# Joining the stages between a recurrence and an attention into one block, with part of the first batch's key norms in it

**Profiler page.** How to read it: one execution, slowest core, us unless ns; L and a number is a source line. 1 busy time by engine, 2 the same in 40 slices (tenths; PEclk the granted TensorE clock), 3 DMA queues, 4 the chain that set the end, 5 groups by cost and what they waited for, 6 DMA issues and landing times. The chain is left out here.

```text
span 2702.8 us, 43253 instructions
## 1 busy us (share of the span) xinstructions
PE 2546.6 (94%) x13772; PEld 1809.8 (67%) x13772; DVE 1696.0 (63%) x3289; ACT 1335.3 (49%) x2172; POOL 954.6 (35%) x569
## 2 busy tenths in 40 slices
PE   8779999999999999999999989869999999999898
PEld 8757777777777777777777768643554544544676
DVE  5766665665666656666666569876767667674422
ACT  0045445544554545544554446514555565656554
POOL 1025555555555555555545522221221212211111
PEclk6589999999999999999999979878999999999899
DMA  3020000000000000000000000023332323311000
GB/s 96 1 91 1 23 23 23 11 12 23 22 15 8 22 23 22 0 23 22 23 0 11 1 1 1 0 52 121 78 79 53 88 56 75 85 46 33 1 3 9
DMA packets 24814, 86.42 MB, mean 32 GB/s; under 512 B 8233, under 2 KB 10726, under 8 KB 24070
## 3 DMA queue, kind: packets, MB, share of 16 engines
q1 hardware_dynamic: 24250, 84.98, 12.0%
q10 hardware_dynamic: 432, 0.07, 0.0%
HBM read 48.61 MB, written 0.82 MB: 18 GB/s over the span
## 5 line engine op out<-in xcount | busy, mean ns | idle before, releaser
L794 POOL TENSOR_TENSOR acc<-acc,p 120x800 f32<-120x800 f32 (+1 forms) x320 | 607.9, 1900 | 536.0 <-ACT p L732 527.6
L645 PE MATMUL pvb<-p,ctxN 120*128 120x400 f32 (+1 forms) x1536 | 580.4, 499 | 4.1 <-DVE oraw L884 3.1
L871 DVE TENSOR_TENSOR p<-ring,krs 120x800 f32<-120x800 f32 (+1 forms) x384 | 378.8, 988 | 267.8 <-PE ring L635 236.9
L711 ACT ACTIVATE sq<-knb 121x512 f32<-121x512 f32 (+1 forms) x372 | 222.4, 598 | 548.9 <-PE knb L567 330.6
L1963 ACT ACTIVATE c_p<-c_ring 120x400 f32<-120x400 f32 (+1 forms) x768 | 344.7, 501 | 270.3 <-PE c_ring L1885 270.3
L732 ACT ACTIVATE p<-p,bias 120x800 f32<-120x800 f32 (+1 forms) x384 | 367.0, 958 | 151.6 <-DVE p L871 150.1
L645 PEld LDWEIGHTS pvb<-p,ctxN 120*128 120x128 f32 (+1 forms) x1536 | 288.2, 189 | 148.8 <-issue 3.8
L2075 DVE TENSOR_REDUCE c_mx<-c_aux 128x1 f32<-128x480 f32 (+3 forms) x624 | 358.4, 649 | 3.8 <-PE c_aux L1867 0.9
L633 PE MATMUL ring<-qp_high,ctx_high 128*120 128x400 f32 (+1 forms) x768 | 337.3, 439 | 8.9 <-DVE p L871 8.9
L1885 PE MATMUL c_ring<-c_qstack,c_kstack 97*120 97x400 f32 (+1 forms) x768 | 250.7, 407 | 23.8 <-ACT c_p L1963 16.3
L635 PE MATMUL ring<-qp_high,ctx_low 128*120 128x400 f32 (+1 forms) x768 | 265.5, 346 | 0.0
(11 more groups left out here) (266 smaller groups left out, 3919.7 us busy)
## 6 DMA issues: line engine op xcount, KB each, us to landing
c_kstack<-c_khigh SPq DMA_DIRECT2D x128, 180.5 KB, 3.8
ctx_in<-in_ctxT SPq DMA_DIRECT2D x16, 722.0 KB, 4.1
c_ctxT<-in_ctxT SPq DMA_DIRECT2D x16, 722.0 KB, 4.1
c_kstack<-c_klow SPq DMA_DIRECT2D x64, 180.5 KB, 3.7
ctxN<-in_ctxN SPq DMA_DIRECT2D x16, 720.0 KB
w_up<-in_w_up SPq DMA_DIRECT2D x2, 2048.0 KB
w_down<-in_w_down SPq DMA_DIRECT2D x1, 2048.0 KB
w_down<-in_w_down SPq DMA_DIRECT2D x1, 1024.0 KB
```

What stands on the lines that cost most here:

```text
L645: t = pe.matmul(pvb[:, a, 0:4 * L], ctxN[u][0:rows(c), c, :], p[s % 4][0:rows(c), a * 4 * L:(a + 1) * 4 * L], start=(c == 0), stop=(c == C ...
L794: pool.tensor_tensor(acc[half][0:r, :], acc[half][0:r, :], p[s % 4][0:r, :], ALU.add).then_inc(s_acc, 1)
L871: dve.tensor_tensor(p[s % 4][0:r, :].rearrange("p (a h l) -> p a h l", a=2, h=4), ring[0:r, 2 * (i % 2):2 * (i % 2) + 2, 0:4 * L].rearrang ...
```

**Timings so far.**

| | before |
|---|---|
| time, median of 3 | 2705.58 us |
| profiled execution: time, span | 2704.73 us, 2702.8 us |
| busy: PE, DVE, ACT, POOL | 94%, 63%, 49%, 35% |
| mean granted TensorE clock | 0.95 |

**Reference program.**

```python
_, ys = jax.lax.scan(step, h0, (x_t_first, z_t_first))      # 100 steps
y = jnp.moveaxis(ys, 0, 1)
y = (y - mean) * jax.lax.rsqrt(var + EPS) * ln_w + ln_b
return jnp.einsum('bld,ed->ble', y, Wo) + bo                # added to x, then normalized
...
kh = (kv @ Wk).reshape(b, s, HEADS, HEAD_DIM).transpose(0, 2, 1, 3)
...
var = jnp.mean(jnp.square(x), axis=-1, keepdims=True)       # for keys: per context row and head
return x * jax.lax.rsqrt(var + EPS) * w
...
scores = jnp.einsum('bhld,bhsd->bhls', qh, kh) * (1.0 / np.sqrt(HEAD_DIM))
```

**Modification.** One block, `opening`, takes the place of the five. It works in four groups of four batches and holds eight of the first batch's 24 key-norm units. For these, ScalarE squares 64 columns at a time and sums each head itself with `accum_out`, eight instructions to a unit; VectorE's sum falls away. The copies to the high parts of context and weights move into the recurrence, and their subtractions on GpSimd to the start of the new block. The copies of `wvo` move from VectorE to ScalarE. The semaphores of the two mixture blocks become one shared set, which the later attention's SyncE queue clears (30 `sem_clear`) ahead of its loads.

```diff
-def recurrence(nc, k, x_steps, hidden, pairs):
+def recurrence(nc, k, x_steps, hidden, pairs, parts):
...
@@ -238,6 +239,9 @@
                 act.wait_ge(s_z, g + 1)
                 act.activation(z[:, g * TG:(g + 1) * TG, :].rearrange("p t b -> p (t b)"),
                                zp[:, g, 0:TG * B], ACT.Sigmoid, bias=k["bg"][:, 0:1]).then_inc(s_gate, 1)
+            act.wait_ge(s_load, 16 * len(pairs))
+            for whole, high, low in parts:
+                act.activation(high, whole, ACT.Copy).then_inc(s_high, 1)
...
-def hidden_to_tokens(nc, k, hidden, y):
+def opening(nc, k, hidden, y, x, xT, wkT, wvT, wo, wkq, wvo, parts, kss):
...
+            def turn_hidden(g):
+                if g >= 2:
+                    pe.wait_ge(s_y, g - 1)
+                for a in range(4):
+                    t = pe.transpose(hid[0:L, g % 2, a * D:(a + 1) * D], hidden[:, :, 4 * g + a], k["ident"][:, :])
+                t.then_inc(s_hid, 1)
+            def turn(v, g):
+                if v:
+                    pe.wait_ge(s_evac[0], GROUPS)
+                if g >= 2:
+                    pe.wait_ge(s_evac[v], g - 1)
+                for a in range(4):
+                    pe.wait_ge(s_norm[v], 4 * g + a + 1)
+                    t = pe.transpose(turned[:, g % 2, a * L:(a + 1) * L], what[v][:, 4 * g + a, :],
+                                     k["ident"][0:L, 0:L])
+                t.then_inc(s_turn[v], 1)
+            def project(g):
+                pe.wait_ge(s_evac[0], g + 1)
+                if g >= 2:
+                    pe.wait_ge(s_add, g - 1)
+                for a in range(4):
+                    b = 4 * g + a
+                    t = pe.matmul(prod[0:L, g % 2, a * D:(a + 1) * D], yT[:, b * L:(b + 1) * L], k["woT0"][:, :],
+                                  start=True, stop=True)
+                t.then_inc(s_prod, 1)
...
+            def key_norm(s):
+                c = s // 2
+                if s == 0:
+                    pe.wait_ge(s_low, 2)
+                    pe.wait_ge(s_y, GROUPS)
+                if s >= 2:
+                    pe.wait_ge(s_square, s - 1)
+                at, heads = slice(off(c), off(c) + rows(c)), slice(512 * (s % 2), 512 * (s % 2) + 512)
+                dst = hid[0:rows(c), s % 2, :]
+                (_, ctx_high, ctx_low), (_, wk_high, wk_low) = parts
+                pe.matmul(dst, ctx_high[:, at], wk_high[:, heads], start=True, stop=False)
+                pe.matmul(dst, ctx_high[:, at], wk_low[:, heads], start=False, stop=False)
+                pe.matmul(dst, ctx_low[:, at], wk_high[:, heads], start=False, stop=True).then_inc(s_key, 1)
+            for g in range(GROUPS):
+                turn_hidden(g)
+            fold(0)
+            turn(0, 0)
+            key_norm(0)
+            project(0)
+            turn(0, 1)
+            key_norm(1)
+            project(1)
+            turn(0, 2)
+            key_norm(2)
+            project(2)
+            turn(0, 3)
+            key_norm(3)
+            project(3)
+            fold(1)
+            for g in range(GROUPS):
+                turn(1, g)
+                key_norm(4 + g)
+                if g < 2:
+                    fold(g + 2)
+        @block.scalar
+        def _(act):
+            def root(v, g):
+                act.wait_ge(s_stat[v], 8 * (g + 1))
+                act.activation(sd[v][:, 4 * g:4 * g + 4], mv[v][:, 4 * g:4 * g + 4, 1], ACT.Sqrt,
+                               bias=k["eps"][0:L, 0:1]).then_inc(s_sd[v], 1)
+            def evacuate(v, g):
+                act.wait_ge(s_turn[v], g + 1)
+                src, dst = turned[:, g % 2, 0:N], outT[v][:, g * N:(g + 1) * N]
+                if v:
+                    act.activation(dst, src, ACT.Copy).then_inc(s_evac[v], 1)
+                else:
+                    act.activation(dst, src, ACT.Identity, bias=k["ln_b"][:, 0:1],
+                                   scale=k["ln_w"][:, 0:1]).then_inc(s_evac[v], 1)
+            def folded(r):
+                act.wait_ge(s_wvo, r + 1)
+                for j in range(2):
+                    act.activation(wvo[:, 4 * r + j:4 * r + j + 3:2, :],
+                                   wprod[:, j, 0:2 * D].rearrange("p (a d) -> p a d", a=2), ACT.Copy).then_inc(s_wout, 1)
+            def sum_squares(s):
+                r, c = rows(s // 2), s // 2
+                act.wait_ge(s_key, s + 1)
+                if s >= 2:
+                    act.wait_ge(s_square, s - 1)
+                for h in range(8):
+                    t = act.activation(squares[0:r, s % 2, 64 * h:64 * h + 64], hid[0:r, s % 2, 64 * h:64 * h + 64], ACT.Square,
+                                       accum_out=kss[0:r, c, 8 * (s % 2) + h:8 * (s % 2) + h + 1])
+                t.then_inc(s_square, 1)
+            for g in range(GROUPS):
+                root(0, g)
+            folded(0)
+            act.wait_ge(s_kss, 1)
+            evacuate(0, 0)
+            sum_squares(0)
+            evacuate(0, 1)
+            sum_squares(1)
+            evacuate(0, 2)
+            root(1, 0)
+            sum_squares(2)
+            evacuate(0, 3)
+            root(1, 1)
+            sum_squares(3)
+            folded(1)
+            root(1, 2)
+            evacuate(1, 0)
+            sum_squares(4)
+            folded(2)
+            root(1, 3)
+            evacuate(1, 1)
+            sum_squares(5)
+            folded(3)
+            evacuate(1, 2)
+            sum_squares(6)
+            evacuate(1, 3)
+            sum_squares(7)
+        @block.gpsimd
+        def _(pool):
+            for whole, high, low in parts:
+                pool.tensor_tensor(low, whole, high.bitcast(F32), ALU.subtract).then_inc(s_low, 1)
...
+            def statistics(v, g):
+                for a in range(4):
+                    dve.bn_stats(stats[v][:, 4 * g + a, :], what[v][:, 4 * g + a, :]).then_inc(s_stat[v], 1)
+                for a in range(4):
+                    dve.wait_ge(s_stat[v], 8 * g + a + 1)
+                    dve.bn_aggr(mv[v][:, 4 * g + a, :], stats[v][:, 4 * g + a, :]).then_inc(s_stat[v], 1)
+            def take_hidden(g):
+                dve.wait_ge(s_hid, g + 1)
                 dve.tensor_copy(y[:, 4 * g:4 * g + 4, :].rearrange("l b d -> l (b d)"),
-                                turned[0:L, g, :]).then_inc(s_evac, 1)
+                                hid[0:L, g % 2, :]).then_inc(s_y, 1)
+                dve.wait_ge(s_y, g + 1)
+                statistics(0, g)
+            def normalize(v, g):
+                dve.wait_ge(s_sd[v], g + 1)
+                dve.reciprocal(rstd[v][:, 4 * g:4 * g + 4], sd[v][:, 4 * g:4 * g + 4]).then_inc(s_rstd[v], 1)
+                dve.wait_ge(s_rstd[v], g + 1)
+                for b in range(4 * g, 4 * g + 4):
+                    dve.tensor_scalar(what[v][:, b, :], what[v][:, b, :], mv[v][:, b, 0:1], rstd[v][:, b:b + 1],
+                                      ALU.subtract, ALU.mult).then_inc(s_norm[v], 1)
+            def add(g):
+                xg = x[:, 4 * g:4 * g + 4, :]
+                dve.tensor_tensor(xg, xg, k["bo0_row"][:, :].unsqueeze(1).to_broadcast([L, 4, D]),
+                                  ALU.add).then_inc(s_bias, 1)
+                dve.wait_ge(s_prod, g + 1)
+                dve.wait_ge(s_bias, g + 1)
+                flat = xg.rearrange("l b d -> l (b d)")
+                dve.tensor_tensor(flat, flat, prod[0:L, g % 2, :], ALU.add).then_inc(s_add, 1)
+                dve.wait_ge(s_add, g + 1)
+                statistics(1, g)
...
+            normalize(0, 0)
+            normalize(0, 1)
+            normalize(0, 2)
+            add(0)
+            normalize(0, 3)
+            add(1)
+            normalize(1, 0)
+            add(2)
+            normalize(1, 1)
+            add(3)
+            normalize(1, 2)
+            normalize(1, 3)
+            constants()
...
-def fold_weights(nc, k, wkT, wvT, wo, wkq, wvo, parts):
...
@@ -506,11 +680,18 @@
-        before = [("q", QUERIES), ("q", QUERIES + 1)] + [("k", s) for s in range(8)] + [("t", TURNS), ("t", TURNS + 1)]
-        for s in range(8, NS):
+        DONE = 8
+        def with_done(j, s):
+            return 1 + DONE if isinstance(j, int) and j == 0 and s == DONE else 1
+        before = [("q", QUERIES), ("q", QUERIES + 1)] + [("k", s) for s in range(DONE, DONE + 8)]
+        before += [("t", TURNS), ("t", TURNS + 1)]
+        for s in range(DONE + 8, NS):
             before.append(("k", s))
-            if s in (10, 12, 14, 16):
-                before.append(("a", ABSORBS + (s - 10) // 2))
+            if s % 2:
+                before.append(("a", ABSORBS + (s - DONE - 9) // 2))
...
-                pe.matmul(dst, ctx_low[u][:, at], wk_high[:, heads], start=False, stop=True).then_inc(s_kn, 1)
+                pe.matmul(dst, ctx_low[u][:, at], wk_high[:, heads], start=False, stop=True).then_inc(s_kn, with_done(j, s))
...
             take_bias(0, 0)
             for what, i in before:
@@ -932,9 +1112,9 @@
```

(163 more changed lines are left out.)

2 lines of the change are left out of this document (removed).

**Estimate beforehand.** The stretch from recurrence to first score bounds later work, with ScalarE the new block's likely limit. 8 us saved in the start-up, 2 (block) and 1 (clears) given back: 5 us net, 2700.5 us; predicted 2700.0 us, range 2692 to 2708.

**Effect.** The kernel now needs 0.56% less time.

| | before | after |
|---|---|---|
| time, median of 7 | 2705.58 us (2700.4 to 2711.2) | 2692.61 us (2689.19 to 2696.56) |
| ratio, 95% interval | | 0.9944 (0.9932 to 0.9957) |
| profiled execution: time, span | 2704.73, 2702.8 us | 2690.65, 2688.9 us |
| recurrence's last step begins | 101.66 | 101.77 |
| attention's first copy begins | 145.65 | 135.40 |

The change makes the kernel about 13 us faster by the medians (the interval of the ratio is 12 to 18 us), where 5.6 were forecast; 2692.61 us is inside the stated range, at its lower end. In the profiled executions the span falls by 13.9 us. The first score comes 16.9 us earlier and the second attention still 17.1 us earlier; 3.2 us are given back behind that.

A forecast was written before the change was run, and what follows sets the result against it.

The forecast's parts named there:

- The forecast's sum: Whole kernel: 8 us saved in the attention's start-up, 2 and 1 us given back, 5 us net, 2700.5 us.
- the cost of the short squares: New block, ScalarE: 0.35 to 0.4 us per short accumulating square, 3 us a unit, 24 us in all.
- the block's limit: New block: ScalarE likely limits it, ending about 46 us after the recurrence, 2 us later than the five blocks.
- this way down: Short accumulating square on ScalarE costs 0.25 us, below the root: the kernel takes 2692 us; no separate chance given.
- the start-up: From 161.63 us to the first score: 17.0 us for 16 units, about half with eight, so 8 us saved.
- the clears: Second attention: thirty clears ahead of the context load push it back, estimated at 1 us.
- Its other way: Accumulating square costs 0.6 us, adding some 14 us on ScalarE: the kernel takes 2712 us; no separate chance given.
- the chain to the second turn: Attention's start-up, through queries and turns to 161.63 us: stays, since sixteen of the key units still fill it.
- the half: From 161.63 us to the first score: with eight units and four absorb units, about half of 17.0 us should remain.
- The forecast's rule: Recurrence's last step to first score matmul: whatever this stretch loses or gains reaches the end one for one.

The follow-up runs named there:

- run 1: Not a follow-up run: the words are a verb and a time, in "TensorE's six matmuls there then run 1 us longer".

**Why the prediction was right in direction and wrong in size.**

**The main cause.** The measured gain of 13 us comes from the stretch between the recurrence and the attention: it took 44.0 us as five blocks and 33.6 us as one, and the attention's start-up behind it lost another 6.6 us; some 3 us are given back in the second attention. With the key-norm units taken out of it again, the joined block is 12.5 us shorter than the five: 5.2 us since VectorE is no longer held by GpSimd, 7.2 by the joining. The forecast's sum had 5 us in all, with the joined block 2 us longer than the five.

**The step that failed: the cost of the short squares, and with it the block's length.** The forecast made ScalarE the block's limit, with 0.35 to 0.4 us for one short accumulating square, 24 us for the 64 of them, and so 46 us for the block. The square of 64 columns and the read of its accumulator together cost 0.20 us, 12.8 us in all, which is 11 of the 12 us by which the block was missed. With every such square done twice, so that a head cost 0.40 us, the block took 44.2 us, ScalarE ended it 8 us after VectorE, and the kernel took 2702.58 us: at the assumed cost the forecast of the block was nearly right. The estimate had been made from whole records, 0.31 us for a root of 16 columns, but such records overlap on ScalarE, and what a queue of them costs is the distance between their starts: in the changed kernel a root of 0.30 us at 124.40 us is followed by the next operation at 124.60. The Trainium skill's page "ScalarE: Activation LUTs", section "What ACT_TABLE_LOAD costs", gives 186 ns and 0.833 ns per element for an ACTIVATE with immediate operands, and 93 ns of overlap between neighbours. By that page a square of 64 columns would take an estimated 146 ns. No run has such squares without a read, so the figure isn't tested here: the pair took 0.20 us, with the read starting 0.10 to 0.12 us behind its square.

The forecast had named this way down: at 0.25 us a square, 2692 us. That the measured 2692.6 lies there is in part luck. At 0.20 us its sum comes to about 2689; the start-up gained 1.4 us less than it had and the clears cost 2 us more. Its other way, 2712 us at 0.6 us a square, doesn't follow from its own sum: 14 us more than 2700.5 is about 2714.

**What the forecast left out: what VectorE gains.** Once the squares are cheap, the limit is VectorE's chain, and that had shrunk: in the changed kernel VectorE has no wait of over 0.11 us between its first copy of the states at 103.37 us and its last mask operation, which ends at 132.73; only then do ScalarE's last squares hold the block for 2.4 us. The windows below run from the recurrence's end to the attention's first copy. Behind the stretch and its length they give the busy time and instructions of TensorE, its weight loads, VectorE, ScalarE and GpSimd, then TensorE's granted clock and the DMA's share and rate. Five blocks, before:

```profile
101.84:145.65 43.81, 21.34 (x112) 17.45 (x112) 35.13 (x123) 9.01 (x13) 5.64 (x3) 0.58 0.00 1
```

Five blocks, with the subtractions moved to the first norm:

```profile
101.92:140.49 38.57, 20.76 (x112) 16.88 (x112) 30.46 (x123) 6.66 (x11) 5.53 (x3) 0.59 0.00 1
```

One block, with no key-norm unit in it:

```profile
101.84:133.17 31.33, 21.86 (x112) 17.20 (x112) 28.48 (x126) 10.27 (x25) 5.55 (x2) 0.59 0.00 1
```

The changed kernel, one block with eight units:

```profile
101.94:135.40 33.46, 23.38 (x136) 16.98 (x136) 28.46 (x126) 23.05 (x153) 5.55 (x3) 0.81 0.00 1
```

- VectorE held by GpSimd, 5.2 us. Before, two mask operations of 3.38 and 2.28 us ran beside GpSimd's subtractions; with the subtractions moved to the first norm and the copies that feed them to the recurrence, and nothing else, they took 0.35 and 0.32 us, and the kernel 2702.48 us where the kernel before, beside it, took 2708.05. VectorE's busy time fell by 4.7 us and its idle time stayed at 8.1 to 8.7. The change moves the subtractions too, and the forecast didn't count that.
- The joining, 7.2 us. VectorE's idle time falls from 8.1 to 2.9 us, and 2.0 us of its work go net (the copies of `wvo`, 3.0 us before, went to ScalarE). That a group's copies, roots and transposes now run beside the next group's VectorE work, and that four edges between blocks are gone, is read from the order of the work; no run separates the two. Nor was it tried that holding and joining simply add: the subtractions were not put back beside the mask in the joined block.
- The eight units, 2.1 us of cost. Taken out of the joined block again, they leave it at 31.5 us. With them ScalarE goes from 10.3 to 23.1 us of busy time and ends 2.4 us after VectorE. They ride almost free. TensorE's granted clock over the block is 0.81 with them and 0.59 without, so part of their cost may have been paid back by faster transposes and projections; no run shows how much.

For the first of these the Trainium skill's page "SBUF — State Buffer", section "Who interferes with whom", says that a `tensor_tensor` with both inputs in SBUF contends with GpSimd's reads, that a `tensor_scalar` in its two-port mode does too, and that whoever comes second is blocked for the whole instruction, while an operation with one SBUF input outside those modes is not. The trace agrees in the effect: both mask operations ended with a subtraction, and beside the moved subtractions the norm's statistics took 3.19 us as before (its `tensor_scalar` 4.51 us in place of 4.19); no run shows the port or the mode itself.

**The start-up: 8 us forecast, 6.6 measured.** The forecast left the chain to the second turn as it was, and halved the 17.0 us behind it. The chain stayed (15.98 and 15.89 us), with eight units in it in either kernel, not the sixteen of the forecast. Behind it the other eight left 10.4 us and not 9. The first 4 us of that stretch were at a granted clock of 0.56, a part at 1.2 and a part at 2.4 GHz, and in the kernel before they were so too (0.61). At 2.4 GHz throughout, the stretch took 8.9 us with eight units, in three other runs, and 15.7 us with sixteen, in two, so at like clocks the eight units are worth 6.6 to 6.7 us, and the half was too much to hope for. What decides the clock there is not settled, but the program alone does not: with the clears of the second attention moved, and the same program up to that point, the stretch was granted 2.4 GHz throughout.

**The clears: 1 us forecast, 3 measured.** No row stood behind the 1 us for the thirty semaphore clears that go ahead of the second attention's first load. From the second attention's start to the end of the span it took 899.5 us in the kernel before and in the one with only the subtractions moved, and 902.5 to 902.6 us in the four kernels with thirty clears ahead of the first load. With the clears behind the last transfer it took 899.1. The load is late by 1.7 us and the first projection by 1.5; TensorE's six matmuls there then run 1 us longer than with the clears moved, at a granted clock of 0.52 and not 0.64. Against that run the lag is 3.3 us in the fourth of the sixteen batches and 3.4 in the last.

**The sum.** 10.4 us in the block, 6.6 behind the second turn, 0.1 on the way to the second turn and 0.1 between the first score and the second attention, less 3.2 in the second attention and 0.1 by which the recurrence ended later: 13.9, the difference of the spans. The forecast's rule that what this stretch gains reaches the end one for one agrees with this pair, 16.9 us at the first score and 17.1 us where the second attention begins, but as closely as that by luck. From the first score to the second attention it took 1624.8 and 1624.6 us in these two executions, and 1620.3 to 1627.6 in the other five; with the clears moved, the same program in that part, it took 1620.9. So the spans of two executions can't show a gain to the microsecond; the rows of the stretch itself can.

**What to carry to other kernels.**

Between serial blocks of small operations, ask first which engine's chain is the longest and what its records hold besides its own work: a record many times as long as its neighbours of like size, ending with another engine's, is a wait and not a cost. Price a run of short instructions by the distance of their starts, not by their mean. Then give idle engines next to that chain work that lies on the critical path later, and keep housekeeping of a queue behind the transfer that others wait for.

**What the runs showed of the hardware that was not expected.**

- A square of 64 columns from PSUM and the read of its accumulator took 0.20 us from start to start, a third of the 0.60 us of a square of 512 columns; eight heads with their sums took 1.6 us on ScalarE, beside 0.60 on ScalarE and 0.68 on VectorE without the accumulator.
- VectorE's operations on 192 columns took 3.38 and 2.28 us beside GpSimd's subtraction of SBUF tiles and 0.35 and 0.32 us alone.
- Thirty semaphore clears held SyncE's next transfer by 1.73 us, 58 ns each.
- Behind the second turn of the queries TensorE was granted 0.56 for the first 4 us in the profiled execution of the changed kernel, and 2.4 GHz throughout in that of the kernel with the clears later, which is the same program up to there: 10.4 and 8.9 us to the first score.
